# A wavelet filter kernel: synthesis over four pairs at once instead of two, and elementwise work on two PSUM banks at a time

### What is the reference?

```python
x: (8, 512, 207, 64)                       # batch, time, nodes, channels, float32
sig = x.transpose(0, 2, 3, 1).reshape(-1, T)
a, details = sig, []
for _ in range(3):                         # 8-tap wavelet analysis along time
    a, d = _dwt(a)
    details.append(d)
coeffs = [a] + details[::-1]
# each of the 4 components scaled by a weight per channel
enh = [c * w[i] for i, c in enumerate(coeffs)]
rec = enh[0]
for d in enh[1:]:                          # synthesis back to 512 times
    rec = _idwt(rec[:, :d.shape[-1]], d)
return x + rec @ proj_w.T + proj_b         # proj_w: (64, 64), over the channels
```

### Which lines change?

TensorE's program now goes by groups of four pairs: 16 slots of synthesis in a row, each an upper-half product of slot s and a lower-half product of slot s - 5 (before: lower half two pairs earlier, same window), then two windows analysed, two pairs projected, two analysed, two projected. VectorE scales two banks in one instruction and adds up two banks in one instruction. From group 1 on, ScalarE and GpSimd split two windows of x in one instruction. The low part that VectorE makes is that of the group's first pair, from a mix left in PSUM. The last pairs' lower halves need five extra slots. x_hi, x_lo get 8 sets (6 before), rec 6 (4), xt_sb 6 slots (7). Not shown: the first group comes from a contiguous input tensor, its small tables in one transfer, projection weights ready-made as 128x128, warm-up of 4 matmuls (6), a first small ScalarE activation ahead of the loads' end, and the last two groups stored in halves.

```diff
+SKEW = WINDOWS + 1
+SLOTS_OF_BATCH = PAIRS * WINDOWS
+DUO = 2
-XT_SLOTS = 7
-X_BEFORE_XT = 3
-SPLIT_SETS = 6
-COEF_BANKS = 2
+XT_SLOTS = 6
+SPLIT_SETS = 8
 COEF_SETS = 3
 REC_BANKS = 4
-REC_SETS = 4
-PROJ_BANKS = 2
-WARM_UP = 6
-VECTOR_X_LOW = (1, 3)
-def analyses_of(b):
-    if b == 0:
-        return range(WINDOWS, AHEAD + BATCH)
-    return range(AHEAD + BATCH * b, min(AHEAD + BATCH * (b + 1), STEPS))
-def pairs_of(b, lag):
-    return range(max(BATCH * b - lag, 0), min(BATCH * (b + 1) - lag, STEPS))
-def windows_to_split(b):
-    return range(LEAD + BATCH * b, min(LEAD + BATCH * (b + 1), STEPS))
+REC_SETS = 6
+WARM_UP = 4
...
+UNITS = [(n, 1) for n in range(WINDOWS)] + [(n, DUO) for n in range(WINDOWS, STEPS, DUO)]
+VECTOR_UNITS = (1, 3, 5)
+HALVES_STORED = 2 * PAIRS // DUO
+def unit_of(n):
+    return n if n < WINDOWS else WINDOWS + (n - WINDOWS) // DUO
...
+def slots_of(g):
+    return range(g * SLOTS_OF_BATCH, (g + 1) * SLOTS_OF_BATCH + (SKEW if g == LAST else 0))
+def windows_of(g):
+    first, end = {0: (4, 8), 1: (8, 14)}.get(g, (4 * g + 6, 4 * g + 10))
+    return range(first, min(end, STEPS), DUO)
+def units_of(g):
+    return range(unit_of(4 * g + 10), unit_of(4 * g + 14)) if 4 * g + 14 <= STEPS else range(
+        min(unit_of(4 * g + 10), len(UNITS)), len(UNITS))
+def mixes_of(g):
+    return range(max(4 * g - 2, 0), STEPS if g == LAST else 4 * g + 2)
+def projections_of(g):
+    return range(max(4 * g - 2, 0), STEPS if g == LAST else 4 * g + 2, DUO)
 def vector_splits_rec(n):
...
-    return n % PAIRS == PAIRS - 1
+    return n % PAIRS == 0 or n == STEPS - 1
...
-                sp.dma_start(x_sb[:, 0, w, :], x_in[0, :, w, :]).then_inc(first_loaded[w], 16)
+                sp.dma_start(x_sb[:, 0, w, :], x_first[w]).then_inc(first_loaded[w], 16)
...
-            def half(m, which, w):
+            def half(which, slot):
+                m, w = slot // WINDOWS, slot % WINDOWS
                 g, p = m // PAIRS, m % PAIRS
+                if which == 0 and w % DUO == 0:
+                    pe.wait_ge(scaled, (g * WINDOWS + w) // DUO + 1)
+                if which == 0 and w == 0 and m >= REC_BANKS:
+                    by_pool, by_vector = rec_lows(m - REC_BANKS + 1)
+                    if vector_splits_rec(m - REC_BANKS):
+                        pe.wait_ge(rec_lo_by_vector, by_vector)
+                    else:
+                        pe.wait_ge(mixed, m - REC_BANKS + 1)
+                if which == 1 and w == 0:
+                    pe.wait_ge(half_synthesised, m + 1)
                 rows = slice(HALF_AT[which], HALF_AT[which] + HALVES[which])
                 first = w * WINDOW + HALF_REACH[which][0]
                 begin, end = max(first, 0), min(first + REACH, TIME)
-                return nc.tensor.matmul(rec_ps[:, m % REC_BANKS, begin:end],
-                                        coefs_sb[rows, g % COEF_SETS, w, p * PAIR:(p + 1) * PAIR],
-                                        synthesis_sb[rows, begin - first:end - first],
-                                        start=which == 0 and w == 0, stop=which == 1 and w == WINDOWS - 1,
-                                        skip_group_check=True)
-            def synthesise(b):
-                for i in range(BATCH):
-                    m, before = BATCH * b + i, BATCH * b + i - HALF_LAG
-                    for w in range(WINDOWS):
-                        if m < STEPS:
-                            if w == 0:
-                                pe.wait_ge(scaled, (m // PAIRS + 1) * WINDOWS)
-                                if m >= REC_BANKS:
-                                    pe.wait_ge(mixed, m - REC_BANKS + 1)
-                            mm = half(m, 0, w)
-                            if w == WINDOWS - 1:
-                                mm.then_inc(half_synthesised, 1)
-                        if before >= 0:
-                            if w == 0:
-                                pe.wait_ge(half_synthesised, before + 1)
-                            mm = half(before, 1, w)
-                            if w == WINDOWS - 1:
-                                mm.then_inc(synthesised, 1)
+                mm = nc.tensor.matmul(rec_ps[:, m % REC_BANKS, begin:end],
+                                      coefs_sb[rows, g % COEF_SETS, w, p * PAIR:(p + 1) * PAIR],
+                                      synthesis_sb[rows, begin - first:end - first],
+                                      start=which == 0 and w == 0, stop=which == 1 and w == WINDOWS - 1,
+                                      skip_group_check=True)
+                if w == WINDOWS - 1:
+                    mm.then_inc(half_synthesised if which == 0 else synthesised, 1)
+            def synthesise(g):
+                for slot in slots_of(g):
+                    if slot < STEPS * WINDOWS:
+                        half(0, slot)
+                    if slot >= SKEW:
+                        half(1, slot - SKEW)
...
-            for b in range(BATCHES + 2):
-                if b <= BATCHES:
-                    synthesise(b)
-                for n in analyses_of(b):
-                    analyse(n)
-                if b == 2:
+            for g in range(GROUPS):
+                synthesise(g)
+                if g == 0:
+                    for n in range(WINDOWS, 2 * WINDOWS):
+                        analyse(n)
                     pe.wait_ge(w_hi_made, 1)
                     pe.wait_ge(w_lo_made, 1)
-                for n in pairs_of(b, PROJ_LAG):
-                    project(n)
+                    for n in range(DUO):
+                        project(n)
+                    continue
+                for window, pair in zip_longest(windows_of(g), projections_of(g)):
+                    if window is not None:
+                        for n in range(window, window + DUO):
+                            analyse(n)
+                    if pair is not None:
+                        for n in range(pair, pair + DUO):
+                            project(n)
...
-                nc.scalar.activation(rec_hi[:, i, :], rec_sb[:, i, :], ACT.Copy).then_inc(rec_hi_made, 1)
+                rec = rec_ps[:, n % REC_BANKS, :] if vector_splits_rec(n) else rec_sb[:, i, :]
+                nc.scalar.activation(rec_hi[:, i, :], rec, ACT.Copy).then_inc(rec_hi_made, 1)
...
+            def scale(n):
+                g, w = n // WINDOWS, n % WINDOWS
+                dve.wait_ge(analysed, n + DUO)
+                if w == 0 and g >= COEF_SETS:
+                    dve.wait_ge(synthesised, (g - COEF_SETS + 1) * PAIRS)
+                nc.vector.tensor_tensor(
+                    coefs_sb[:, g % COEF_SETS, w:w + DUO, :].rearrange("k w (n c) -> k (w n) c", n=GROUP_NODES),
+                    coefs_ps[:, :, :].rearrange("k w (n c) -> k (w n) c", n=GROUP_NODES),
+                    scale_sb[:, :].unsqueeze(1).to_broadcast([ROWS, DUO * GROUP_NODES, CHANNELS]),
+                    ALU.mult).then_inc(scaled, 1)
+            def mix(n):
+                g, p, i = n // PAIRS, n % PAIRS, n % REC_SETS
+                dve.wait_ge(synthesised, n + 1)
+                if p == 0:
+                    dve.wait_ge(xt_loaded[g % XT_SLOTS], (g // XT_SLOTS + 1) * 16)
+                rec = rec_ps[:, n % REC_BANKS, :]
+                if not vector_splits_rec(n) and n >= REC_SETS:
+                    by_pool, _ = rec_lows(n - REC_SETS + 1)
+                    dve.wait_ge(rec_lo_by_pool, by_pool)
+                nc.vector.scalar_tensor_tensor(rec if vector_splits_rec(n) else rec_sb[:, i, :],
+                                               xt_sb[:, g % XT_SLOTS, p, :], fine_col, rec,
+                                               ALU.mult, ALU.add).then_inc(mixed, 1)
             def split_rec(n):
                 i = n % REC_SETS
                 dve.wait_ge(rec_hi_made, n + 1)
                 if n >= REC_SETS:
                     dve.wait_ge(projected, n - REC_SETS + 1)
-                nc.vector.tensor_tensor(rec_lo[:, i, :], rec_sb[:, i, :], rec_hi[:, i, :].bitcast(fp32),
+                nc.vector.tensor_tensor(rec_lo[:, i, :], rec_ps[:, n % REC_BANKS, :],
+                                        rec_hi[:, i, :].bitcast(fp32),
                                         ALU.subtract).then_inc(rec_lo_by_vector, 1)
-            def scale(n):
-                g, w = n // WINDOWS, n % WINDOWS
-                dve.wait_ge(analysed, n + 1)
-                if w == 0 and g >= COEF_SETS:
-                    dve.wait_ge(synthesised, (g - COEF_SETS + 1) * PAIRS)
-                nc.vector.tensor_tensor(
-                    coefs_sb[:, g % COEF_SETS, w, :].rearrange("k (n c) -> k n c", n=GROUP_NODES),
-                    coefs_ps[:, n % COEF_BANKS, :].rearrange("k (n c) -> k n c", n=GROUP_NODES),
-                    scale_sb[:, :].unsqueeze(1).to_broadcast([ROWS, GROUP_NODES, CHANNELS]),
-                    ALU.mult).then_inc(scaled, 1)
-            def mix(n):
-                g, p, i = n // PAIRS, n % PAIRS, n % REC_SETS
```

(151 more changed lines are left out.)

154 lines of the change are left out of this document (73 added, 81 removed).

### What does the profiler show before the change?

How to read it: one execution, slowest core, us unless ns; L and a number is a source line. 1 busy time by engine, 2 the same in 40 slices (tenths; PEclk the granted TensorE clock), 3 DMA queues, 4 the chain that set the end, 5 groups by cost and what they waited for, 6 DMA issues and landing times.

```text
span 282.6 us, 6262 instructions; the slowest of 8 cores (278.5 to 282.6 us)
## 1 busy us (share of the span) xinstructions
PE 272.2 (96%) x2300; PEld 211.9 (75%) x2300; DVE 244.9 (87%) x345; ACT 122.6 (43%) x211; POOL 234.2 (83%) x186
## 2 busy tenths in 40 slices
PE   7689999999999999999999999999999999999992
PEld 3366878778787877878787787878778787877870
DVE  1417999999998999999999999999999998999883
ACT  3153463544536345453534545353444535342330
POOL 2286999997999799979997999979997999795550
PEclk9958999999999999999999999999999999999997
DMA  6899999999999999999999999999999994232138
GB/s 119 262 355 336 344 348 394 300 347 369 289 319 356 325 310 311 364 303 299 328 339 275 343 352 305 306 350 330 292 307 372 300 370 177 117 148 114 67 151 267
DMA packets 12982, 82.39 MB, mean 292 GB/s; under 512 B 2063, under 2 KB 2200, under 8 KB 3224
## 3 DMA queue, kind: packets, MB, share of 16 engines
q1 hardware_dynamic: 8496, 55.58, 64.0%
q10 hardware_dynamic: 4392, 26.38, 23.0%
q0 software_dynamic: 64, 0.03, 0.1%
HBM read 54.72 MB, written 27.26 MB: 290 GB/s over the span
## 4 chain that ended last, share of the span: by engine, by line
PE 92%; DMA 3%; DVE 2%; issue 1%; SPq 0%; ACT 0%
PE rec_ps L343 38%; PE coefs_ps L326 12%; PE coefs_ps L335 9%; PE coefs_ps L328 9%; PE proj_ps L373 8%; PE proj_ps L375 8%; PE proj_ps L382 8%; DMA x_sb<-x_in 3%; DVE xt_sb L496 1%; DVE coefs_sb L472 0%; SPq L262 0%; DVE rec_lo L464 0%; ACT x_hi L425 0%; DVE scale_sb L505 0%; DVE x_lo L456 0%
## 5 line engine op out<-in xcount | busy, mean ns | idle before, releaser
L292 POOL TENSOR_TENSOR x_lo<-x_sb,x_hi 128x512 fp32r<-128x512 f32 x102 | 136.2, 1360 | 9.6 <-ACT x_hi L425 9.6
L433 ACT ACTIVATE rec_hi<-rec_sb 128x512 fp32r<-128x512 f32 x104 | 65.9, 634 | 137.3 <-DVE rec_sb L488 135.7
L302 POOL TENSOR_TENSOR rec_lo<-rec_sb,rec_hi 128x512 fp32r<-128x512 f32 x78 | 100.0, 1297 | 30.0 <-ACT rec_hi L433 30.0
L343 PEld LDWEIGHTS rec_ps<-synthesis_sb,coefs_sb 40*128 40x128 f32 (+1 forms) x1664 | 100.5, 189 | 20.0 <-issue 16.8
L343 PE MATMUL rec_ps<-synthesis_sb,coefs_sb 40*128 40x130 f32 (+3 forms) x1664 | 110.4, 279 | 0.9 <-DVE coefs_sb L472 0.9
L488 DVE SCALAR_TENSOR_TENSOR rec_sb<-xt_sb,fine_sb,rec_ps 128x512 f32<-128x512 f32 x104 | 76.0, 743 | 11.8 <-PE rec_ps L343 7.0
L472 DVE TENSOR_TENSOR coefs_sb<-coefs_ps,scale_sb 105x512 f32<-105x512 f32 x104 | 70.2, 688 | 11.6 <-PE coefs_ps L335 8.1
L496 DVE SCALAR_TENSOR_TENSOR xt_sb<-proj_ps,bias_sb,xt_sb 128x512 f32<-128x512 f32 x104 | 74.1, 748 | 0.6
L425 ACT ACTIVATE x_hi<-x_sb 128x512 fp32r<-128x512 f32 x104 | 59.4, 617 | 10.8 <-DMA x_sb<-x_in 7.3
L326 PE MATMUL coefs_ps<-x_hi,analysis_lo 128*105 128x512 f32 x104 | 47.3, 454 | 2.2 <-DVE coefs_sb L472 2.2
L335 PE MATMUL coefs_ps<-x_lo,analysis_hi 128*105 128x512 f32 x104 | 42.5, 408 | 0.0
(11 more groups left out here) (16 smaller groups left out, 17.8 us busy)
## 6 DMA issues: line engine op xcount, KB each, us to landing
xt_sb<-xt_in SPq DMA_DIRECT2D x26, 1024.0 KB, 15.2
x_sb<-x_in SPq DMA_DIRECT2D x25, 1024.0 KB, 11.6
out<-xt_sb ACTq DMA_DIRECT2D x25, 1024.0 KB, 11.1
x_sb<-x_in SPq DMA_DIRECT2D x4, 256.0 KB, 5.7
out<-xt_sb SPq DMA_DIRECT2D x4, 256.0 KB, 4.4
synthesis_sb<-synthesis_m ACTq DMA_DIRECT2D x1, 53.3 KB, 9.3
analysis_sb<-analysis_m ACTq DMA_DIRECT2D x1, 52.5 KB, 4.0
w_sb<-w_t POOLq DMA_DIRECT2D x2, 16.0 KB, 8.6
```

The source lines that it names most:

```text
L292: nc.gpsimd.tensor_tensor(x_lo[:, i, :], x_sb[:, g % X_SLOTS, w, :], x_hi[:, i, :].bitcast(fp32), ALU.subtract).then_inc(x_lo_by_pool, 1)
L302: nc.gpsimd.tensor_tensor(rec_lo[:, i, :], rec_sb[:, i, :], rec_hi[:, i, :].bitcast(fp32), ALU.subtract).then_inc(rec_lo_by_pool, 1)
L343: return nc.tensor.matmul(rec_ps[:, m % REC_BANKS, begin:end], coefs_sb[rows, g % COEF_SETS, w, p * PAIR:(p + 1) * PAIR], synthesis_sb[row ...
```

### How fast was the old version?

| | us |
|---|---|
| time, median of 3 runs | 285.16 (284.9 to 285.79) |
| profiled execution, its own time | 284.5 |
| its span, slowest core (cores 278.5 to 282.6) | 282.6 |
| TensorE matmul busy | 272.2 (96%) |
| VectorE busy | 244.9 (87%) |
| GpSimd busy | 234.2 (83%) |
| ScalarE busy | 122.6 (43%) |
| bytes read from and written to HBM | 54.72 MB, 27.26 MB |

### Faster or slower?

New time over old: 1.049, so slower.

The changed kernel takes 298.86 us (298.18 to 298.92) against 285.03 us beside it: ratio 1.049, interval 1.044 to 1.055, so it is slower by some 14 us. The prediction was 276.5 us, faster.

What follows compares the result with a forecast made beforehand. The prediction took TensorE to bound the kernel (92% of the chain of waits), with VectorE and GpSimd close behind. Its terms: 285.2 - 4 - 6 - 1 + 2.6 = 276.8 us, stated as 276.5 us, range 268 to 285.

Steps and rivals of the forecast that it cites:

- fewer passages between stages: Steps into and out of TensorE's synthesis, some 0.16 us together above ordinary spacings, are halved: 26 x 0.16 = 4 us less.
- short products side by side: In the synthesis, 88-column products beside 82-column ones save at most 0.08 us per two pairs, 8 us; counted as 6 us.
- waits of TensorE on VectorE's two-bank instructions: Both banks must be scaled before the next two windows, covered by 1.4 us of projection: 0.1 us per group, 2.6 us more.
- 1 us of gain: At the kernel's start and end, better overlap was to save 1 us.
- strongest way to slower: Two-bank instructions save nothing, TensorE waits 0.2 us at both hand-overs per group, short products gain nothing: about 290 us; slower 0.11.

### Why was the prediction wrong?

The prediction said 276.5 us: less for fewer passages between stages, less for short products side by side, and only 2.6 us more for waits of TensorE on VectorE's two-bank instructions. The kernel took 298.9 us.

**The main cause of the slowdown is the hand-over of two banks at a time, by scaling and addition together.** With VectorE back to one bank per instruction and everything else of the change kept, the kernel took 280.3 us, 18.6 us less than the changed kernel and 1.6% less than the kernel before. The prediction saw the mechanism and sized it at 0.1 us per group of four pairs, counting the scaling alone. In the middle of the kernel a group takes 10.32 us, and 9.63 us with one bank per instruction, so it is 0.69 us, 0.38 us of it inside the synthesis and 0.31 us between analyses and projections. That alone makes 22 x 0.69 = 15 us in the middle. Three gaps of 1.47 us of TensorE between projections at the end, of 0.24 to 0.59 us with one bank, are the rest.

**Which step failed.** The term of 2.6 us for the waits was mis-sized. It was worked out for one instruction, the scaling, against the 1.4 us of passes that project two pairs. The scaling alone, with the additions back to one bank, costs 10.10 - 9.63 = 0.47 us per group instead of 0.1 us, and together with the addition 0.69 us. Three things were left out.

- The addition has the same form: it takes 1.28 us, starts only when both pairs are projected, and holds both banks until its end. With the scaling alone set back to one bank nothing was gained (299.9 us), as TensorE then waited for the addition at the next hand-over, ahead of the second projection of a group: 0.46 us between two passes where 0.23 us is usual.
- VectorE's next instructions wait behind the long one. The program has a mix (the addition of the fine component, which drains a reconstructed pair's PSUM bank) behind the addition. In the changed kernel's trace the addition that starts at 146.47 us keeps the mixes behind it until 147.67 us, and the third pair's synthesis needs the PSUM bank that the first of these mixes frees. TensorE's weight loads stood still for 0.38 us after 32 of 64. With the addition put behind the two mixes, the same instructions of the same length, the synthesis went from 4.24 to 3.86 us and the kernel from 298.9 to 290.2 us. The mixes' order and the four PSUM banks of the reconstructed pairs stood in the code, and the prediction did not follow them.
- At the start and the end nothing lies between some of the hand-overs. The prediction counted 1 us of gain there. The two-bank instructions alone, in the kernel before, left its time per group at 9.89 us and still cost about 6 us of time (291.3 us), by gaps of 1.4 to 1.5 us at both ends and a longer stretch at half the clock on the slowest core. In the changed kernel the start is slower by some 4 us even with one bank per instruction (its fourth synthesis of four pairs starts at 53.13 us, before at 48.07 us with 1.4 us fewer projection passes done); which part of the new start costs this is open.

A two-bank instruction does save VectorE's time: 1.224 us against 2 x 0.688, which makes a fixed part of some 0.15 us. The Trainium skill, "VectorE: DVE Perf Modes", section on the TRN2 errata, gives (N + 151) / 0.96 ns for an fp32 tensor_tensor addition of N elements. That makes an estimate of 691 ns for 512 and 1224 ns for 1024, and the traces agree with 688 to 691 and 1224 ns, for a multiplication with one source in PSUM. Of the 21 us by which VectorE is busy for less than before, the two-bank form is 15 us (223.8 against 239.0 us with one bank). They bought nothing, as VectorE did not bound the kernel (the one with 239.0 us took 280.3 us), while the first bank came free after 1.22 or 1.28 us instead of about 0.7 us.

**The short products.** The prediction took 6 us off because an 88-column product now runs beside an 82-column one. This saving is zero. With half of all columns left out of the kernel before, 32 synthesis instructions took 1.93 us instead of 1.98 us, and the difference lies behind the last of them. The weight loads set the pace, one every 111.5 ns in each of the two row groups, however many columns follow. The Trainium skill, "TensorE: Matmul & The Clock Gate", section "LDWEIGHTS (loading the stationary operand)", gives columns / 1.2 ns and says that the number of rows does not matter. For the 128 columns here that is an estimate of 107 ns, and the traces agree within 5%, with 111.5 ns from one load of 40 or 41 rows to the next.

**What was right.** Four pairs in a row do save passages between stages. With one bank per instruction a group takes 9.63 us against 9.89 us, 0.26 us less; 0.16 us, or 4 us in all, were predicted. The analyses and projections of a group give 0.17 us of it (5.76 us against 5.93 us), the size predicted. The other 0.10 us are in the synthesis, 3.86 us against 2 x 1.98 us, and were not counted: the 0.30 us from the last weight load to the next stage come once instead of twice, which is 0.19 us less beyond a load's step. Against that, the lower row group loses 0.10 us once per group, as one step between its loads takes 0.21 us where the program first has a lower half wait for its upper half; that this wait is the cause was not tested. The prediction's own strongest way to slower was waits at both hand-overs; it put 0.2 us on each, where together 0.69 us were lost, and gave that a chance of 0.11. A wait that depends on a cover of 1.4 us against an instruction of 1.2 to 1.3 us plus drain and semaphore was too close for that.

**The clock.** A core of the changed kernel ran at half the clock at the start for a mean of 13.7 us, a core of the kernel before for 5.1 us. These stretches of the two kernels' slowest cores show it (start and end, length, busy us of TensorE's matmuls and weight loads, VectorE, ScalarE and GpSimd, then the granted clock, the share of DMA and GB/s; 0.50 is the level of 1.2 GHz):

```profile
13.00:30.00 17.00, 15.43 (x72) 11.79 (x72) 6.00 (x8) 5.56 (x8) 7.46 (x5) 0.50 0.98 341
...
13.00:23.40 10.40, 9.52 (x30) 7.02 (x31) 2.74 (x5) 4.53 (x9) 8.25 (x7) 0.51 0.97 338
```

Both follow idle time of TensorE, 3.67 us in the changed kernel and 2.21 us before. With two more warm-up matmuls the mean of the cores came down to 6.4 us of half clock, but the slowest core still had 10.2 us of it (17.1 us in the changed kernel) and longer idle times ahead of it, and the time stayed at 298.8 us. The clock is not what the two-bank instructions cost: with one bank per instruction the mean is still 12.4 us, and the time 280.3 us. How much of the loss at the start belongs to the clock and how much to the gaps is left open; it is within the 4 us that lie outside the middle.

### What carries over to other kernels?

One instruction over two PSUM banks is cheaper for the engine that drains them, but with only two banks it turns a double buffer into a single one: the producer waits for drain, semaphores and the whole of the longer instruction, unless other work of at least that length always stands between. Count this at every hand-over, at the start and the end too, and follow the next instructions of the engine that drains: what it does late frees some other bank late. If the draining engine is not the bound, keep one bank per instruction, or put the long one behind whatever the bounding engine needs first.

### What did the runs show of the hardware?

- An fp32 product of 40 rows by 128 columns costs its two weight loads: 111.5 ns from one load to the next in a row group, at 130, 88, 65 and 44 columns alike; two row groups run side by side at this pace each.
- Undoing one of two waits can give nothing: with the scaling back to one bank a group of four pairs gains 0 us, with the addition 0.22 us, with both 0.69 us.
- Half clock at the start is no measure of a core's time by itself. In one execution of the changed kernel with two more warm-up matmuls, two cores with 10.2 us of it took 297.5 and 294.7 us, two with none 292.1 and 292.3 us, and their idle times at the start differ as well.
